# A two-layer interaction tower on one core: another order for the first tiles, and neighbouring products of layer 1 formed in one instruction

## The diff under test

Table rows of samples 128 to 255 come in four parts of 32 samples instead of two of 64. For the first two steps, right operands, transposes, the taking of the next tile, the activation of layer 0 and its low part have places of their own (`START_...`); in all later steps right operands 2 and 3 are made before the first pair instead of before the third. Gathers are spread over the steps in another way, in step 0 behind the low parts. The loads of the first tile's left operand are shared by two queues. Where two neighbouring pairs of layer 1 have the same right operand, neither is of kind D and their ring buffers lie side by side, VectorE multiplies both in one instruction of 2048 columns (`with_next`) and signals both at its end.

```diff
@@ -55,7 +55,7 @@
-PARTS = [4, 2, 2, 1]
+PARTS = [4, 4, 2, 1]
 PART_LIST = [(m, p) for m in range(NBLK) for p in range(PARTS[m])]
 PART_NO = {x: n for n, x in enumerate(PART_LIST)}
 FIRST_TILE = [m * TPB + p * (TPB // PARTS[m]) for m, p in PART_LIST]
@@ -63,7 +63,7 @@
 LOW_LAG = 2
 DVE_LATE = 2
-PE_RIGHT = {0: (13, 1), 1: (14, 1), 2: (2, 0), 3: (2, 0), 4: (2, 0), 5: (5, 0), 6: (8, 0), 7: (11, 0)}
+PE_RIGHT = {0: (13, 1), 1: (14, 1), 2: (0, 0), 3: (0, 0), 4: (2, 0), 5: (5, 0), 6: (8, 0), 7: (11, 0)}
 PE_ROWS = 14
 ACT_X = 15
 ACT_RELU0 = 9
@@ -73,6 +73,40 @@
 DVE_SUM0 = 6
 DVE_SUM1 = 9
+START_RIGHT = {0: (0, 3), 1: (0, 5), 2: (0, 5), 3: (0, 5), 4: (1, 4), 5: (1, 6), 6: (1, 9), 7: (1, 11)}
+START_ROWS_2 = (1, 5)
+START_X_2 = (1, 6)
+START_LOW_X_2 = (1, 8)
+START_RELU0 = (1, 2)
+START_LOW_Y = (1, 4)
+def right_place(t, g):
+    at, ahead = PE_RIGHT[g]
+    return START_RIGHT[g] if t == 1 else (t - ahead, at)
+def rows_place(t):
+    return START_ROWS_2 if t == 2 else (t - 2, PE_ROWS)
+def x_place(t):
+    return START_X_2 if t == 2 else (t - 2, ACT_X)
+def low_x_place(t):
+    return START_LOW_X_2 if t == 2 else (t - 2, DVE_LOW_X)
+def relu0_place(t):
+    return START_RELU0 if t == 0 else (t, ACT_RELU0)
+def low_y_place(t):
+    return START_LOW_Y if t == 0 else (t, DVE_LOW_Y)
 PICK_OF = {0: 0, 1: 1, 2: 2, 3: 3, "mix": 4}
 NPICK = 5
@@ -101,7 +135,7 @@
 def gathers_of_step(s):
     todo = [(n, j) for n in range(GATHERED_FIRST, len(PART_LIST)) for j in range(gathers_in(n))]
-    done = [min(len(todo), 8 * x if x <= 6 else 48 + 36 * (x - 6) // 5) for x in (s, s + 1)]
+    done = [min(len(todo), (0, 2)[x] if x < 2 else 12 + 39 * (x - 2) // 5) for x in (s, s + 1)]
     return todo[done[0]:done[1]]
@@ -139,6 +173,15 @@
 DONE = contraction_counts()
+def with_next(s, j):
+    if j < NP0 or j + 1 >= NP or not present(s, j) or PAIRS[j][0] != PAIRS[j + 1][0]:
+        return False
+    if "D" in KIND[j:j + 2] or RING_NO[s, j] % RING == RING - 1:
+        return False
+    return not (j > NP0 and with_next(s, j - 1))
 PARTS_TO_FINISH = sum(1 for m, _ in PART_LIST if PARTS[m] < 4)
@@ -268,6 +311,18 @@
                                      m % ROW_BLOCKS * K:(m % ROW_BLOCKS + 1) * K],
                                 grouped[q * ns:(q + 1) * ns, n % 2, 0:nf, :]).then_inc(rows_in[n], 16)
+        def put_left(queue, t, a):
+            slot = t % LEFTS
+            queue.dma_start(left[:, slot * SLOTS + 1 + a, :],
+                            x_dram[slot, U * a:U * (a + 1), :].unsqueeze(0).broadcast_to([V, U, COLS])) \
+                .then_inc(left_two if a < 2 else left_in, 16)
+        def put_mix(queue, t, b):
+            slot, n = t % LEFTS, U * SHIFTS
+            queue.dma_start(left[n * b:n * (b + 1), slot * SLOTS + MIX, :],
+                            x_dram[slot, V * b + U:V * (b + 1), :].unsqueeze(1).broadcast_to([U, SHIFTS, COLS])) \
+                .then_inc(left_in, 16)
         @block.sync
         def _(sp):
             sp.dma_start(idx[:], ids).then_inc(ids_in, 16)
@@ -305,15 +360,10 @@
                 else:
                     sp.wait_ge(left_two, 16 * 2 * t)
                     sp.wait_ge(left_in, 16 * LEFT_DMAS * t)
-                for a in range(NA):
-                    sp.dma_start(left[:, slot * SLOTS + 1 + a, :],
-                                 x_dram[slot, U * a:U * (a + 1), :].unsqueeze(0).broadcast_to([V, U, COLS])) \
-                        .then_inc(left_two if a < 2 else left_in, 16)
-                for b in range(NBX):
-                    n = U * SHIFTS
-                    sp.dma_start(left[n * b:n * (b + 1), slot * SLOTS + MIX, :],
-                                 x_dram[slot, V * b + U:V * (b + 1), :].unsqueeze(1)
-                                 .broadcast_to([U, SHIFTS, COLS])).then_inc(left_in, 16)
+                for a in (0, 2, 4) if t == 0 else range(NA):
+                    put_left(sp, t, a)
+                for b in (0, 1) if t == 0 else range(NBX):
+                    put_mix(sp, t, b)
             sp.wait_ge(transposed, TILES)
             sp.dma_start(top2, wt2.rearrange("(p n) c -> p n c", p=P)).then_inc(small_in, 16)
@@ -364,8 +414,12 @@
                 todo = gathers_of_step(s)
                 for n, j in enumerate(lows):
                     for part, number in todo[len(todo) * n // len(lows):len(todo) * (n + 1) // len(lows)]:
+                        if s:
+                            gather(part, number)
+                    low(s, j)
+                if s == 0:
+                    for part, number in todo:
                         gather(part, number)
-                    low(s, j)
             pool.wait_ge(transposed, TILES)
             nc.gpsimd.memset(top1[:, 0, :], 0.0).then_inc(top_zeroed, 1)
@@ -379,7 +433,7 @@
                 else:
                     pe.wait_ge(gathered[n], 16 * gathers_in(n))
                 if t >= 2:
-                    pe.wait_ge(multiplied, MULT[t - 2, LAST[6]] + 1 if t > 2 else MULT[0, LAST[2]] + 1)
+                    pe.wait_ge(multiplied, MULT[t - 2, LAST[6]] + 1 if t > 2 else MULT[1, LAST[2]] + 1)
                 elif t == 1:
                     pe.wait_ge(x_stored, 1)
                     pe.wait_ge(x_lo, 1)
@@ -394,8 +448,7 @@
                 bank = BANK[g]
                 if g < NGX:
                     pe.wait_ge(x_lo, s + 1)
-                    if bank == ROWS_BANK:
-                        pe.wait_ge(x_stored, min(s + 2, TILES))
+                    if bank == ROWS_BANK and s != 1:
                         pe.wait_ge(x_lo, min(s + 2, TILES))
                     if s >= 2:
                         pe.wait_ge(multiplied, MULT[s - 1, LAST[g + NGX]] + 1)
@@ -404,6 +457,8 @@
                     src = xs[:, s % 2, :]
                 else:
                     pe.wait_ge(y_lo, s)
+                    if bank == ROWS_BANK and s == 1:
+                        pe.wait_ge(x_lo, 3)
                     if s < TILES:
                         pe.wait_ge(multiplied, MULT[s, LAST[g - NGX]] + 1)
                     else:
@@ -473,11 +528,13 @@
             pe.wait_ge(w1_in, 32)
             for n in range((TILES + 1) * NP + LOW_LAG):
                 s, j = divmod(n, NP)
-                if j == PE_ROWS and s + 2 < TILES:
-                    transpose(s + 2)
-                for g, (at, ahead) in PE_RIGHT.items():
-                    if at == j and 1 <= s + ahead <= (TILES - 1 if g < NGX else TILES):
-                        make_right(s + ahead, g)
+                for t in (s + 1, s + 2):
+                    if 2 <= t < TILES and rows_place(t) == (s, j):
+                        transpose(t)
+                for g in (0, 1, 3, 2, 4, 5, 6, 7):
+                    for t in (s, s + 1):
+                        if 1 <= t <= (TILES - 1 if g < NGX else TILES) and right_place(t, g) == (s, j):
+                            make_right(t, g)
                 if present(s, j):
                     if KIND[j] == "N":
                         contract_plain(s, j)
@@ -583,7 +640,17 @@
                 nc.vector.tensor_reduce(h_in[half, layer, at:at + ns], sums.rearrange("p t b -> p b t"), AX.X,
                                         ALU.add).then_inc(h_ready, 1)
+            def ring_free(n):
+                if n >= RING:
+                    old = IN_RING[n - RING]
+                    if KIND[old[1]] == "P":
+                        dve.wait_ge(lo_by_pool, P_NO[old] + 1)
+                    else:
+                        dve.wait_ge(contracted, DONE[old])
             def multiply(s, j):
+                if j and with_next(s, j - 1):
+                    return
                 groups, slots = PAIRS[j]
                 for g in sorted(set(groups)):
                     if FIRST[g] == j:
@@ -605,12 +672,14 @@
                     nc.vector.tensor_tensor(pprod[:], r, two, ALU.mult).then_inc(multiplied, 1)
                     return
                 n = RING_NO[s, j]
-                if n >= RING:
-                    old = IN_RING[n - RING]
-                    if KIND[old[1]] == "P":
-                        dve.wait_ge(lo_by_pool, P_NO[old] + 1)
-                    else:
-                        dve.wait_ge(contracted, DONE[old])
+                ring_free(n)
+                if with_next(s, j):
+                    ring_free(n + 1)
+                    nc.vector.tensor_tensor(prod[:, n % RING:n % RING + 2].rearrange("p r e c -> p (r e) c"),
+                                            right[:, bank, :].unsqueeze(1).broadcast_to([P, 4, COLS]),
+                                            left[:, base + slots[0]:base + slots[0] + 4, :], ALU.mult) \
+                        .then_inc(multiplied, 2)
+                    return
                 nc.vector.tensor_tensor(prod[:, n % RING], r, two, ALU.mult).then_inc(multiplied, 1)
             def low(s, j):
@@ -637,10 +706,12 @@
                     sum1((s - 3) // 2)
                 if j == DVE_SUM1 + 1 and s % 2 == 1 and 3 <= s <= TILES:
                     finish((s - 3) // 2, 1)
```

(24 more changed lines are left out.)

## The program it belongs to

```python
e = jnp.stack([tbl_0[ids[:, 0]], ..., tbl_47[ids[:, 47]]], axis=1)   # 512 x 48 x 32
x0 = jnp.transpose(x, (0, 2, 1)); xk = x0                            # x = e
for i, (W, b) in enumerate(((W0, b0), (W1, b1))):                    # W0: 48*48 x 128, W1: 48*64 x 128
    fv = xk.shape[2]
    cross = jnp.einsum('bkf,bkg->bkfg', x0, xk).reshape(x.shape[0], K, F * fv)
    z = jax.nn.relu(jnp.einsum('bkc,cd->bkd', cross, W) + b)
    if i != 1:
        xk, direct = jnp.split(z, 2, axis=2)
    else:
        direct = z
    results.append(direct)
out = jnp.concatenate(results, axis=2).sum(axis=1)
...
h = jnp.maximum(h @ W_top1 + b_top1, 0.0)
h = jnp.maximum(h @ W_top2 + b_top2, 0.0)
y = h @ W_top3
```

## Baseline

| | |
|---|---|
| time, median of 3 runs (lowest to highest) | 1004.53 us (1003.11 to 1005.78) |
| profiled execution: its own time, its span | 1005.47 us, 1003.6 us |
| TensorE busy, matmul | 941.4 us (94%) |
| TensorE busy, weight loads | 624.1 us (62%) |
| VectorE busy | 870.6 us (87%), 790 instructions |
| GpSimd busy | 801.8 us (80%) |
| ScalarE busy | 556.4 us (55%) |
| VectorE products `prod` (L614) | 416 instructions, mean 1217 ns, 71.2 us idle before them |
| TensorE transposes of rows (L388) | 288, 24.6 us busy |

### Its profile

One profiled execution on the slowest core, in us unless ns is written; L12 is line 12 of the kernel. 1 busy time (PEld: TensorE's weight loads), 2 busy tenths in 40 slices (PEclk: granted clock), 3 DMA queues, 4 the chain that ended last, 5 costly groups with the idle time before them and its releaser, 6 DMA issues. The chain is left out here.

```text
span 1003.6 us, 10454 instructions
## 1 busy us (share of the span) xinstructions
PE 941.4 (94%) x3528; PEld 624.1 (62%) x3528; DVE 870.6 (87%) x790; ACT 556.4 (55%) x586; POOL 801.8 (80%) x455
## 2 busy tenths in 40 slices
PE   0569999999999999999999999998999999999988
PEld 0346666666666666666666666665666666666654
DVE  4358999989999999999999999998899999999981
ACT  1245555665565565656656565555656555555532
POOL 7868999998989998988989999986666766666751
PEclk9979999999999999999999999999999999999999
DMA  4643213343332333353212523331222322213000
GB/s 146 170 91 86 53 46 80 82 97 81 80 74 48 67 76 81 81 97 82 71 40 60 93 80 82 81 81 22 62 74 78 76 77 77 48 49 89 1 0 7
DMA packets 62119, 71.95 MB, mean 72 GB/s; under 512 B 27810, under 2 KB 31138, under 8 KB 61811
## 3 DMA queue, kind: packets, MB, share of 16 engines
q1 hardware_dynamic: 55122, 68.03, 27.8%
q0 software_dynamic: 6144, 3.16, 1.9%
q10 hardware_dynamic: 800, 0.10, 0.1%
HBM read 65.74 MB, written 3.15 MB: 69 GB/s over the span
## 5 line engine op out<-in xcount | busy, mean ns | idle before, releaser
L349 POOL TENSOR_TENSOR prod_lo<-prod,prod_hi 128x1024 fp32r<-128x1024 f32 x256 | 613.7, 2400 | 143.5 <-ACT prod_hi L672 140.1
L614 DVE TENSOR_TENSOR prod<-right,left 128x1024 f32<-128x1024 f32 x416 | 490.3, 1217 | 71.2 <-PE right L412 60.5
L672 ACT CAST prod_hi<-prod 128x1024 fp32r<-128x1024 f32 x256 | 268.6, 1049 | 277.8 <-DVE prod L614 273.7
L443 PE MATMUL acc<-prod_hi,w_hi 128*128 128x512 f32 x768 | 314.3, 409 | 19.4 <-ACT prod_hi L672 18.9
L432 PE MATMUL acc<-prod,w_full 128*128 128x512 f32 x640 | 304.5, 599 | 3.5 <-DVE prod L614 3.5
L454 PE MATMUL acc<-prod_lo,w_hi 128*128 128x512 f32 x768 | 303.7, 477 | 4.2 <-POOL prod_lo L349 4.0
L444 PE MATMUL acc<-prod_hi,w_lo 128*128 128x512 f32 x768 | 303.5, 395 | 0.0
L454 PEld LDWEIGHTS acc<-prod_lo,w_hi 128*128 128x128 f32 x768 | 144.9, 189 | 100.8 <-issue 74.6
L443 PEld LDWEIGHTS acc<-prod_hi,w_hi 128*128 128x128 f32 x768 | 145.2, 189 | 87.5 <-ACT prod_hi L672 41.4
L432 PEld LDWEIGHTS acc<-prod,w_full 128*128 128x128 f32 x640 | 122.0, 191 | 96.0 <-issue 78.3
L672 ACT CAST prod_hi<-pprod 128x1024 fp32r<-128x1024 f32 x128 | 129.9, 1015 | 70.9 <-DVE pprod L605 66.0
(11 more groups left out here) (49 smaller groups left out, 284.3 us busy)
## 6 DMA issues: line engine op xcount, KB each, us to landing
left<-x_dram SPq DMA_DIRECT2D x192, 256.0 KB, 3.6
left<-x_dram SPq DMA_DIRECT2D x96, 80.0 KB
x_dram<-x_full SPq DMA_DIRECT2D x32, 96.0 KB
grouped<-in_tables,idx POOLq DMA_INDIRECT x144, 2.4
prod<-in_w_split SPq DMA_DIRECT2D x2, 1024.0 KB, 6.9
rows<-grouped SPq DMA_DIRECT2D x8, 192.0 KB, 6.3
rows<-in_tables,idx POOLq DMA_INDIRECT x48
rows<-grouped SPq DMA_DIRECT2D x14, 48.0 KB, 4.1
```

Of the source, the lines that this page charges most:

```text
L349: nc.gpsimd.tensor_tensor(prod_lo[:, n % SPLIT_RING], prod[:, RING_NO[s, j] % RING], prod_hi[:, n % SPLIT_RING].bitcast(F32), ALU.subtract) \
L443: nc.tensor.matmul(acc, w_hi[:, 2 * w + e, :], hi, start=(j in (0, NP0) and e == 0), stop=False)
L614: nc.vector.tensor_tensor(prod[:, n % RING], r, two, ALU.mult).then_inc(multiplied, 1)
L672: nc.scalar.copy(prod_hi[:, n % SPLIT_RING], src).then_inc(hi_ready, 1)
```

## On the chip

The kernel now needs 1.2% more time.

The changed kernel took 1017.54 us (median of 4 runs, 1017.33 to 1017.56) against 1005.15 us before (1003.11 to 1005.93): a ratio of 1.0121, 95% interval 1.0109 to 1.0134. It is slower by 12.4 us, outside the forecast range. In the kernels of the experiments they shift by a few lines again.

What follows compares the result with a forecast made beforehand. TensorE was taken to bound the loop, with little room. Sum: 1004.5 - 17 (mutual waits) - 7 (start) - 3.5 (table rows) + 4 (transposes) = 981 us, range 965 to 1001 us.

Steps and rivals of the forecast that it cites:

- the 3.5 us wait for table rows: A single wait for gathered table rows in the loop; earlier gathers should remove it, -3.5 us.
- the additional transposes: On TensorE, 64 more transposes than the profile's 288: at most 5.5 us of cost, taken as +4 us.
- the rival: Late first halves of merged pairs reach TensorE in full, time near 1014 us; chance of slower overall 0.12.
- the strongest way to the other side: First half of a merged pair comes 1.07 us later; one such delay per tile over 31 tiles loses 33 us.
- VectorE's and TensorE's waits on each other: In the loop, TensorE waits for rounded products, VectorE for right operands; early operands and merging give back 17 us.
- VectorE's wait at the fifth pair: VectorE idle for a right operand, 1.83 us ahead of one product; should mostly go with early operands.
- two gaps: At the start, GpSimd's late first low part and TensorE's 4.64 us wait for the next tile's product; together -7 us.

## Looking back

### Why the prediction was wrong

I forecast 981 us, 23 us or so of gain in sum; the kernel lost 12.4 us.

**The main cause of the loss is a wait that the prediction didn't have: GpSimd's gathers waited for one of the two buffers of gathered rows.** A part's first gather may start only when the part two before it has been copied out, and SyncE issues that copy only behind the operand loads of the tile before the part's first one. With parts of 32 samples, for samples 128 to 255, a part lasts two tiles instead of four, so two buffers hold half the time of work. GpSimd then waited 17.4 us and 3.0 us; its subtractions stood behind the gather, and TensorE stood still for 14.4 us. With a third buffer and nothing else changed the kernel took 998.1 us, 19.4 us less. The prediction counted the new order of the gathers only as a gain, the 3.5 us wait for table rows, and put nothing against it but the additional transposes. The 3.5 us wait did go, but I had compared the gathers with the tiles that need the rows and not with the buffers that the gathers need. So where the sum had -3.5 us for the gathers, it lacked +19.4 us.

**Merging was mis-sized.** I took it for nearly neutral: one instruction of 2048 columns takes 2.29 us, two of 1024 take 2.36 us, and the late first half I left to the rival. Measured, it costs 13.5 us (998.1 us with merging, 984.7 us without, third buffer in both). The delay that I named as the strongest way to the other side, 1.07 us, is the right one for most of it: with only those merged pairs that begin with a pair rounded by ScalarE the kernel took 995.9 us, 11.2 us over no merging, with only the others 984.5 us. The remaining 2 us or so show only with all pairs merged and stay unexplained. The delay doesn't cost one per tile, 33 us, as TensorE mostly has other work in hand: in 660 us of the first of these two kernels it waited longer than 1 us for a rounded product only eight times, each time behind a reduction by VectorE, which had used up the lead. The saving itself was small: where the late hand-over did no harm, in the 58 other pairs, it moved the kernel by no more than 0.2 us, which is within the spread of the runs. The Trainium skill, "VectorE: DVE Perf Modes", section "The TRN2 errata — SBUF-src ops pay a fixed extra latency per instruction", says that a single large tile pays this latency once and many small tiles pay it each. The trace agrees with 0.07 us per merged pair (2.29 against 2.36 us), one of whose two operands lies in SBUF.

**The early right operands were right as a mechanism, but their term was not.** I expected 17 us back from VectorE's and TensorE's waits on each other, for operands and merging together. Together they gave 4.2 us: 1002.3 us with operands late and no merging, 998.1 us with both, third buffer in both. The operands alone gave 17.6 us (1002.3 us late, 984.7 us early, single pairs); that this lies near 17 is chance, as the 17 were meant for both. TensorE's wait for rounded products fell from 24.4 to 3.8 us in 660 us, as I had expected in kind. VectorE's wait at the fifth pair went too, but one of up to 1.2 us at the sixth took its place, so that its waits for right operands fell from 39.4 to 22.4 us only, and TensorE's wait for GpSimd's low parts rose from 4.5 to 12.1 us.

**The start was wrong.** I took 7 us from two gaps. By tile 3 the changed kernel was level with the one before (87.89 and 87.85 us). The low parts did move forward, by 3.6 us, but an activation that TensorE needs was put behind ScalarE's second rounding of the next tile, whose product came late because VectorE had waited 2.3 us for a load. TensorE then had 6.4 us of idle time ahead of tile 1 instead of 4.6 us. That this order is what took the gain is read from the timeline; no run moves the activation.

**The transposes** took 27.5 us instead of 24.6 us of TensorE's busy time, 2.9 us for the 4 that I took; their effect on the time wasn't measured apart.

The sum as measured, one step after the other: start, parts and pace of the gathers -3.3 us (forecast for start, gathers and transposes: -6.5), early operands -17.6, merging +13.5, waits for a gather buffer +19.4, together +12.0 us; against the kernel before as measured beside the changed one it is 12.4 us. Without merging and with a third buffer the kernel took 984.7 us, ratio 0.980 (0.978 to 0.982). That is another kernel than the one forecast, and that it comes near 981 us is in part luck, by the 17 us above; but it shows that the gains were there, and that two costs of the same change went over them.

### What to carry to other kernels

When work is cut into smaller parts that rotate through a fixed number of buffers, the buffers hold less time of work: ask when the consumer empties a buffer, not only when it needs the next. A transfer that waits in the queue of an engine with computing to do stops that computing too. And merging two instructions moves the first one's hand-over to the end of the second: it is free only where the reader of the first half isn't the one that the bottleneck waits for.

### What the runs showed of the hardware that was not expected

After the stall TensorE's granted clock was 0.50, the lower of its levels (1.2 GHz), for some us. Windows of the changed kernel (start and end, length, busy time and instructions of each engine, granted clock, DMA share, GB/s):

```profile
300.00:323.00 23.00, 22.52 (x95) 15.28 (x94) 21.69 (x17) 13.24 (x14) 18.98 (x11) 1.00 0.27 62
...
341.00:345.00 4.00, 4.00 (x10) 3.08 (x10) 0.00 (x0) 0.00 (x0) 3.83 (x3) 0.50 0.03 4
345.00:360.00 15.00, 14.13 (x53) 9.75 (x52) 12.43 (x10) 7.03 (x8) 14.28 (x10) 0.99 0.04 5
```

Before that TensorE had been idle for 14.43 us; from 345 us on the clock was 0.99 again. So the stall cost more than its own length: in these 4 us a matmul of 512 columns took 0.63 us and not 0.39 us. VectorE, waiting for the right operand that TensorE made at the end of this stretch, waited 15.71 us.
